# Mixture of experts: sixteen passes run into one another, and a quarter of one rounding moved from ScalarE to GpSimd

### What is the reference?

```python
def _more_forward(x, Wg, bg, W1, b1, W2, b2):      # B=4 S=512 H=128 F=512 E=4 R=4 TOPK=2
    b, s, h = x.shape
    cur = x
    for r in range(R):
        flat = cur.reshape(-1, h)
        logits = flat @ Wg[r] + bg[r]
        vals, idx = jax.lax.top_k(logits, TOPK)
        w = jax.nn.softmax(vals, axis=-1)
        cw = jnp.sum(jax.nn.one_hot(idx, E, dtype=flat.dtype) * w[..., None], axis=1)
        hmid = jax.nn.gelu(jnp.einsum('nh,ehf->enf', flat, W1) + b1[:, None, :])
        y = jnp.einsum('enf,efh->enh', hmid, W2) + b2[:, None, :]
        out = jnp.einsum('ne,enh->nh', cw, y)
        cur = cur + out.reshape(b, s, h)
    return cur
```

### Which lines change?

While a pass runs, TensorE now makes the logits of the next pass after its own first hidden group, and turns the next pass's weights after its fourth hidden group. The fourth output group and its gather move behind the next pass's first hidden group. VectorE and ScalarE follow that order. ScalarE leaves out the rounded gelu of every fourth chunk: GpSimd makes the high half from the full one, and VectorE waits for it. The turned weights get a PSUM bank of their own. The first and the last round stand outside the loop.

```diff
-        gate = Ring(c, nc, "gate", [psum[0]], 2 * B, 2 * B)
         hid = Ring(c, nc, "hid", psum[1:5], E * FC * B, E * FC * B)
         ye = Ring(c, nc, "ye", psum[5:7], E * B, E * B)
+        logit_bank, turn_bank = psum[0], psum[7]
+        lg_full, lg_free = sem("lg_full", c), sem("lg_free", c)
+        ct_full, ct_free = sem("ct_full", c), sem("ct_free", c)
+        hr_in = sem("hr_in", c)
+        N = R * B
         block = c.enter_context(nc.Block())
+
+        def rounds(eng, unit):
+
+            for b in range(B):
+                unit(0, b)
+            with eng.Fori(1, R - 1) as r:
+                for b in range(B):
+                    unit(r, b)
+            for b in range(B):
+                unit(R - 1, b)
+
+        def following(r, b):
+
+            if b + 1 < B:
+                return r, b + 1
+            if isinstance(r, int) and r == R - 1:
+                return None
+            return r + 1, 0
...
-                sp.wait_ge(gate.free[0], 2 * i + 2)
+                sp.wait_ge(ct_free, i + 1)
...
-                hidden(0)
-                hidden(1)
-                bank, q, full, free = gate_c.next()
-                pe.wait_ge(cw_done, i + 1)
-                for t in range(NT):
-                    last = nc.tensor.transpose(bank[0:E, t * P:(t + 1) * P], cw[:, t, :], ident)
-                last.then_inc(full, 1)
-                outputs(0)
-                hidden(2)
-                outputs(1)
-                hidden(3)
-                outputs(2)
-                outputs(3)
...
+            def unit(r, b):
+                nxt = following(r, b)
+                hidden(r, b, 0)
+                if nxt:
+                    logits(*nxt)
+                if b > 0:
+                    outputs(r, b - 1, E - 1)
+                elif not (isinstance(r, int) and r == 0):
+                    outputs(r - 1, B - 1, E - 1)
+                hidden(r, b, 1)
+                outputs(r, b, 0)
+                hidden(r, b, 2)
+                outputs(r, b, 1)
+                hidden(r, b, 3)
+                if nxt:
+                    turns(*nxt)
+                outputs(r, b, 2)
 
             pe.wait_ge(w_in, 6 * 16)
+            logits(0, 0)
+            pe.wait_ge(wl_in, 1)
+            turns(0, 0)
             pe.wait_ge(wl_in, 2)
-            body(0)
-            with pe.Fori(1, R) as r:
-                body(r)
+            rounds(pe, unit)
+            outputs(R - 1, B - 1, E - 1)
...
+            def hidden(r, b, e):
+                i = r * B + b
+                _, q, full, _ = of(ye, r, b, E, e)
+                wait(act, full, q)
+                for f in range(FC):
+                    bank, q, full, free = of(hid, r, b, E * FC, e * FC + f)
+                    act.wait_ge(full, q + 1)
+                    wait(act, hl_in, E * FC * i + FC * (e - 1) + f + 1)
+                    first = nc.scalar.activation(hf[:, f, :], bank[:, :], ACT.Gelu_apprx_tanh, bias=b1[:, e, f:f + 1])
+                    if f == FC - 1:
+                        first.then_inc(free, 1)
+                    else:
                         nc.scalar.activation(hh[:, e % 2, f, :], bank[:, :], ACT.Gelu_apprx_tanh,
                                              bias=b1[:, e, f:f + 1]).then_inc(free, 1)
...
-                hidden(0)
-                act.wait_ge(z_done, i + 1)
-                nc.scalar.activation(th[:, :, :], z[:, :, :], ACT.Tanh).then_inc(th_done, 1)
-                hidden(1)
-                bank, q, full, free = gate_c.next()
-                act.wait_ge(full, q + 1)
-                wait(act, cw_out, 16 * i)
-                nc.scalar.activation(cwT[:, :], bank[0:E, :], ACT.Copy).then_inc(free, 1)
-                hidden(2)
-                hidden(3)
...
+            def unit(r, b):
+                nxt = following(r, b)
+                hidden(r, b, 0)
+                hidden(r, b, 1)
+                if nxt:
+                    tanh(*nxt)
+                hidden(r, b, 2)
+                hidden(r, b, 3)
+                if nxt:
+                    move_weights(*nxt)
 
             act.wait_ge(w_in, 6 * 16)
             nc.scalar.activation(w1h[:, :, :], w1[:, :, :], ACT.Copy).then_inc(wh_in, 1)
             nc.scalar.activation(w2h[:, :, :, :], w2[:, :, :, :], ACT.Copy).then_inc(wh_in, 1)
-            body(0)
-            with act.Fori(1, R) as r:
-                body(r)
+            tanh(0, 0)
+            move_weights(0, 0)
+            rounds(act, unit)
...
+            def low(r, b, e):
+                for f in range(FC):
+                    _, q, _, free = of(hid, r, b, E * FC, e * FC + f)
+                    dve.wait_ge(free, q + 1)
+                    if f == FC - 1:
+                        dve.wait_ge(hr_in, E * (r * B + b) + e + 1)
+                    v.tensor_tensor(hl[:, e % 2, f, :], hf[:, f, :], hh[:, e % 2, f, :].bitcast(F32),
+                                    ALU.subtract).then_inc(hl_in, 1)
+
+            def gather(r, b, e):
+                i = r * B + b
+                ys = yT[:, b, 1:S + 1]
+                bank, q, full, free = of(ye, r, b, E, e)
+                dve.wait_ge(cb_in[e], 16 * i + 16)
+                dve.wait_ge(full, q + 1)
+                if e > 0:
+                    dve.wait_ge(acc_in, (E - 1) * i + e)
+                elif b > 0 or not (isinstance(r, int) and r == 0):
+                    dve.wait_ge(y_done, i)
+                v.scalar_tensor_tensor(out=part[:, :], in0=bank[:, :], scalar=b2[:, e:e + 1], in1=cb[:, e, :],
+                                       op0=ALU.add, op1=ALU.mult).then_inc(free, 1)
+                dve.wait_ge(free, q + 1)
+                if e + 1 < E:
+                    v.tensor_tensor(acc[:, :], ys if e == 0 else acc[:, :], part[:, :], ALU.add).then_inc(acc_in, 1)
+                else:
+                    v.tensor_tensor(ys, acc[:, :], part[:, :], ALU.add).then_inc(y_done, 1)
...
+                nxt = following(r, b)
+                low(r, b, 0)
+                if b > 0:
+                    gather(r, b - 1, E - 1)
+                elif not (isinstance(r, int) and r == 0):
+                    gather(r - 1, B - 1, E - 1)
+                if nxt:
+                    first_part, second_part = choose(*nxt)
+                    first_part()
+                low(r, b, 1)
+                gather(r, b, 0)
+                low(r, b, 2)
+                if nxt:
+                    second_part()
+                gather(r, b, 1)
+                low(r, b, 3)
+                gather(r, b, 2)
 
             dve.wait_ge(w_in, 6 * 16)
+            first_part, second_part = choose(0, 0)
+            first_part()
             dve.wait_ge(wh_in, 1)
             nc.vector.tensor_tensor(w1l[:, :, :], w1[:, :, :], w1h[:, :, :].bitcast(F32), ALU.subtract).then_inc(wl_in, 1)
             dve.wait_ge(wh_in, 2)
+            second_part()
             nc.vector.tensor_tensor(w2l[:, :, :, :], w2[:, :, :, :], w2h[:, :, :, :].bitcast(F32), ALU.subtract)\
                 .then_inc(wl_in, 1)
-            body(0)
-            with dve.Fori(1, R) as r:
-                body(r)
-            dve.wait_ge(y_done, R * B)
+            rounds(dve, unit)
+            gather(R - 1, B - 1, E - 1)
+            dve.wait_ge(y_done, N)
...
-            def unit(r, b):
+            def rounded(r, b, e):
+                _, q, _, free = of(hid, r, b, E * FC, e * FC + FC - 1)
+                pool.wait_ge(free, q + 1)
+                nc.gpsimd.tensor_tensor(hh[:, e % 2, FC - 1, :], hf[:, FC - 1, :], ones[:, 0:1].broadcast_to([P, S]),
+                                        ALU.mult).then_inc(hr_in, 1)
+
+            def inputs(r, b):
                 i = r * B + b
                 if not (isinstance(r, int) and r == 0):
                     pool.wait_ge(y_done, i - B + 1)
-                wait(pool, gate.full[0], 2 * (i - 1) + 1)
+                if not (isinstance(r, int) and r == 0 and b == 0):
+                    pool.wait_ge(lg_full, i + 1)
                 y = yT[:, b, 1:S + 1]
                 nc.gpsimd.tensor_tensor(yh[:, b % 2, :], y, ones[:, 0:1].broadcast_to([P, S]), ALU.mult).then_inc(y_in, 1)
                 pool.wait_ge(y_in, 2 * i + 1)
                 nc.gpsimd.tensor_tensor(yl[:, b % 2, :], y, yh[:, b % 2, :].bitcast(F32), ALU.subtract).then_inc(y_in, 1)
 
-            for b in range(B):
-                unit(0, b)
-            with pool.Fori(1, R) as r:
-                for b in range(B):
-                    unit(r, b)
+            def unit(r, b):
+                nxt = following(r, b)
+                rounded(r, b, 0)
+                rounded(r, b, 1)
+                if nxt:
+                    inputs(*nxt)
+                rounded(r, b, 2)
+                rounded(r, b, 3)
+
+            inputs(0, 0)
+            rounds(pool, unit)
```

(159 more changed lines are left out.)

22 lines of the change are left out of this document (removed).

### What does the profiler show before the change?

The page is one execution under the profiler, slowest core; times in us unless marked ns, Lnnn a source line. Parts: engine busy times, 40 slices in busy tenths (PEclk is TensorE's granted clock), DMA queues, the critical chain, the costliest instruction groups (busy, mean ns, idle before and its releaser), DMA issues. The chain is left out here.

```text
span 2865.5 us, 59670 instructions
## 1 busy us (share of the span) xinstructions
PE 2596.3 (91%) x17807; PEld 1956.4 (68%) x17807; DVE 2238.5 (78%) x4251; ACT 2128.1 (74%) x5666; POOL 1676.6 (59%) x1633
## 2 busy tenths in 40 slices
PE   6775999999999999999999999999998787898897
PEld 3553777777776777677777777677775476666766
DVE  4554988898887888888888888888884565777776
ACT  2441888988887888888888888888886244676675
POOL 1562877787776777787777777687774252101100
PEclk8896999999999999999999999999999898999999
DMA  2343000100001000100001000100000100110111
GB/s 92 132 153 119 7 7 5 50 14 14 6 6 47 21 6 6 48 13 13 6 6 47 22 5 6 48 13 13 6 6 1 47 1 2 44 45 30 44 44 44
DMA packets 70321, 88.88 MB, mean 31 GB/s; under 512 B 12665, under 2 KB 43179, under 8 KB 70123
## 3 DMA queue, kind: packets, MB, share of 16 engines
q1 hardware_dynamic: 70123, 86.99, 9.5%
HBM read 57.46 MB, written 20.05 MB: 27 GB/s over the span
## 5 line engine op out<-in xcount | busy, mean ns | idle before, releaser
L997 ACT ACTIVATE loc_ex<-loc_sm,loc_mx 128x160 f32<-128x160 f32 (+1 forms) x1536 | 624.4, 412 | 1.4 <-DVE loc_mx L1165 0.9
L1382 POOL TENSOR_TENSOR loc_ex<-loc_ex,loc_rr 128x1024 f32<-128x1024 f32 x192 | 363.6, 1893 | 274.5 <-DVE loc_rr L1139 273.6
L1345 POOL TENSOR_TENSOR loc_qk<-loc_qk,loc_t 128x512 f32<-128x512 f32 x384 | 476.2, 1266 | 26.0 <-DVE loc_t L1108 26.0
L1356 POOL TENSOR_TENSOR loc_qk<-loc_qk,loc_rn 128x512 f32<-128x512 f32 x384 | 398.4, 1068 | 157.3 <-DVE loc_rn L1090 157.3
L732 PE MATMUL banks<-loc_wh,loc_xh 128*128 128x512 f32 x576 | 292.1, 507 | 42.7 <-DVE loc_t L1108 24.8
L943 ACT ACTIVATE loc_sq<-banks 128x512 f32<-128x512 f32 x384 | 225.9, 595 | 129.3 <-PE banks L732 96.3
L1151 DVE TENSOR_TENSOR loc_sm<-banks,cst 128x960 f32<-128x960 f32 (+3 forms) x288 | 286.4, 994 | 21.5 <-PE banks L812 21.4
L960 ACT ACTIVATE loc_pT<-banks 128x512 f32<-128x512 f32 x384 | 226.7, 590 | 98.4 <-PE banks L744 98.4
L1165 DVE TENSOR_REDUCE loc_mx<-loc_sm 128x6 f32<-128x960 f32 (+3 forms) x288 | 287.1, 997 | 9.1
L997 ACT ACTIVATION_READ_ACCUMULATOR loc_ex<-loc_sm,loc_mx 128x1 f32 x1536 | 293.4, 191 | 0.0
L1106 DVE TENSOR_TENSOR loc_qk<-banks,loc_tab 128x512 f32<-128x512 f32 x384 | 263.7, 687 | 36.3 <-ACT loc_sq L943 31.4
(11 more groups left out here) (235 smaller groups left out, 6054.8 us busy)
## 6 DMA issues: line engine op xcount, KB each, us to landing
moe_spread<-expert_weights SPq DMA_DIRECT2D x64, 256.0 KB, 3.8
A_raw<-L_ffn_Wqkv SPq DMA_DIRECT2D x18, 512.0 KB, 4.0
qkv_high<-A_high SPq DMA_DIRECT2D x18, 512.0 KB, 2.7
qkv_low<-A_low SPq DMA_DIRECT2D x18, 512.0 KB, 2.9
loc_wh<-qkv_high SPq DMA_DIRECT2D x36, 256.0 KB, 3.0
loc_wl<-qkv_low SPq DMA_DIRECT2D x36, 256.0 KB, 3.5
loc_Vb<-loc_V SPq DMA_DIRECT2D x288, 32.0 KB, 1.9
loc_wo<-L_ffn_Wo SPq DMA_DIRECT2D x6, 512.0 KB, 4.2
```

What stands on the lines that cost most here:

```text
L997: last = nc.scalar.activation(ex[:, jt % 2, i, lo:W + P], sm[:, i // 2, i % 2, lo:W + P], ACT.Exp, bias=mx[:, jt % 2, i:i + 1], accum_out= ...
L1345: g.tensor_tensor(x, x, t2[:, s, :, :], ALU.add).then_inc(join_in.sem, 1)
L1356: g.tensor_tensor(x, x, rn[:, jn % 2, at:at + 8].unsqueeze(2).broadcast_to([P, 8, DH]), ALU.mult)\
L1382: g.tensor_tensor(e, e, inv.unsqueeze(2).broadcast_to([P, 8, P]), ALU.mult).then_inc(p_in.sem, 1)
```

### How fast was the old version?

| | before |
|---|---|
| median of three runs | 2859.31 us |
| the profiled execution | 2867.64 us |
| its span in the profile | 2865.5 us |
| busy over the span: PE, DVE, ACT, POOL | 91%, 78%, 74%, 59% |
| the sixteen passes | about 436 us of the span, from 2418.8 us on |
| mean granted TensorE clock in them | 0.99 |

### What did the forecast say?

The prediction took TensorE to pace the experts' stage, with no engine filling it. Closing its waits gains 73 us and 22 us come back: 2859 - 51 = 2808 us, range 2793 to 2834.

### Faster or slower?

The edit saved 1.8% of the run time.

The kernel takes 2807.36 us after the change (median of 4 runs, 2806.03 to 2811.57) against 2859.22 us before: a ratio of 0.9818, 95% interval 0.9801 to 0.9835, 52 us less. The profiled execution has a span of 2809.5 us.

The account below looks back on a forecast made before the run.

Parts of the forecast that it names:

- three recurring waits: TensorE's weight loads in the experts' stage: 22.8 us for hidden banks, 32.1 for low halves, 18.3 for routing weights.
- two terms: Experts' stage: 73 us gained by closing TensorE's waits, less 22 us lost to VectorE's slowing and a longer start.
- The size of the gain: Experts' stage: nearly all of TensorE's 73.2 us of waits, 4.6 us a pass, should go.
- The size of what comes back: Experts' stage: 18 us from VectorE slowed beside GpSimd plus 4 us for a longer start, 22 us.
- A longer start: Start of the experts' stage: 4 us lost.
- VectorE's loss beside GpSimd: VectorE's chain in each pass, slowed while GpSimd works: 1.1 us a pass, 18 us.
- The place of that loss: VectorE's chain is tightest where last gather, router and second expert's low halves follow each other, once a pass: 1.1 us.
- The rival that GpSimd's rounding lies fully in the path: Each expert's path, 64 times 1.34 us: 85 us lost against 73 gained, about 2871 us; slower given 0.05.

### Why was the prediction right, and where two of its sizes and one reading were off?

The prediction was 2808 us, and 2807 us were measured. The kernel is faster because TensorE, which paces the experts' stage, no longer stands still in the middle of its passes: the idle time of its weight loads in three recurring waits fell from 73.2 to 10.6 us, and the stage from 434.7 to 382.3 us. That mechanism was predicted. Its two terms were each too large, by 13 and 14 us, and cancelled, so a hit to 1 us is luck.

- **The main cause.** It said that TensorE lost its time in three recurring waits (22.8 us for banks, 32.1 us for low halves, 18.3 us for routing weights) and that other matmuls, put into the holes, would close them. That is what happened: with the new order alone, and ScalarE rounding everything, 1.3 us of the 73.2 us were left, in the last pass, and the ratio to before was 0.9778, better than the change's 0.9818. What it did not see is that putting the router ahead is hardly needed: with only the fourth expert's output group put behind the next pass's first hidden group, and the router left in its pass, the ratio was 0.9792. The next pass's first hidden group gives the fourth expert's low halves time, and the deferred group stands between the first and the second hidden group, so that ScalarE can empty banks and the router can finish. With only the router ahead the ratio was 0.9878.
- **One reading was wrong: the 32.1 us were not all for low halves.** In each pass of the kernel before, TensorE went on 0.78 us after the last low half and 0.12 us after VectorE's gather of the second expert, which frees the PSUM bank of the fourth output: about 12 us of the 32.1 us. That gather stood behind the fourth expert's low halves; the change puts it ahead of them, a third move that the prediction did not name. Where the fourth output still follows the third in its own pass, the last pass of the new order with ScalarE rounding everything, the wait is 1.26 us in place of 2.02. The ratio 0.9878 with only the router ahead holds this part too. With the fourth output deferred, no run takes the gather back, so what it adds there is not shown.
- **The size of the gain: 73.2 us said, about 60 us found.** With the new order alone the stage went from 434.7 to 374.8 us, 59.9 us. The idle time of weight loads overstates what TensorE loses, because a weight load already counts as waiting while the matmul ahead of it still runs (2.02 against 1.62 us at one fourth output): the matmuls themselves stood idle only 5.8 us for banks, 25.8 us at the fourth output and 11.7 us for the routing weights, 43.3 us in all. What was won lies between the two sums.
- **The size of what comes back: 22 us said, about 8 us found.** A longer start was put at 4 us; the first hidden matmul came 8.9 us after the layer norm's last write before and 9.5 us after, 0.6 us. VectorE's loss beside GpSimd was put at 1.1 us a pass, 18 us; taking GpSimd's rounding out shortened the stage by 7.5 us (382.3 to 374.8), under half a microsecond a pass.
- **The place of that loss was right.** It was foreseen where the last gather, the router and the second expert's low halves follow each other. There TensorE's one remaining recurring wait stands, some 0.6 us before the second expert's output group, with the four low halves taking 4.19 us where they took 2.50 us before. It takes GpSimd's rounding and its splitting of the next pass's input together: without the rounding that wait was gone, and with the split moved one rounding later it was gone as well (10.6 us fell to 1.9 us, all in the last pass), but 18.6 us appeared at the routing weights.
- **The rival that GpSimd's rounding lies fully in the path did not come about.** It put 85 us on the rounding; 7.5 us were found. In other orders the rounding cost more: in the old order it alone made the kernel 1.75% slower, the stage by 51.6 us, and with the router ahead but the fourth output in its own pass it made the stage 438.0 us long in place of 400.2 and ate the whole gain (ratio 1.001 in place of 0.9878). The deferred output group is what hides most of it.
- **The relief of ScalarE brought nothing.** It took 64 gelus, 46 us added up and 34 us of ScalarE's busy time, off an engine for which TensorE no longer waited in the new order. The change is faster in spite of this half: without it the kernel took 2801.5 us where the kernel before took 2865.0.

The contention itself has a page in the Trainium skill. "SBUF — State Buffer", section "Who interferes with whom", states that a VectorE operation with two SBUF inputs contends with a GpSimd operation that reads SBUF, and that the second to issue blocks until the first is finished, while a VectorE operation with at most one SBUF input (outside the two-port modes) does not contend. The traces agree: in the changed kernel VectorE's gather, with one tensor in PSUM and one in SBUF, took 736 to 754 ns in all 64 cases, while the subtraction of two SBUF tensors took from 676 to 1532 ns; and with the split one rounding later a 128x16 product of two SBUF tensors that met GpSimd's operation ended with it, after 1.24 us in place of 0.16.

### What carries over to other kernels?

When a pipeline is drained at the end of each pass, move the last dependent matmul group behind the first independent one of the next pass; look first for the one group that fills several holes, before the whole schedule is rewritten. Ask of every piece of work that is moved off an engine whether anybody waits for that engine; if not, the move can only cost: here 7.5 us of latency and contention. Where a wait stands for several things, compare its end with the end of each of them: a wait put down to one operation can end with the next one in the same queue. Here the sum of idle weight loads, 73.2 us, was more than closing the waits brought (59.9 us), and the idle time of the matmuls, 43.3 us, was less.

### What did the runs show of the hardware that was not expected?

- Longer waits can cost twice. In the old order with GpSimd's rounding, where TensorE's weight loads waited up to 2.8 and 2.9 us at two places of a pass, the granted clock fell to 0.93 over the stage, and stretches of matmuls at 1.2 GHz (0.43 us apart in place of 0.23) followed many of the waits. With waits of up to 2.0 us, as before the change, it stayed at 1.00, and with up to 2.2 us, in the change without the deferred output, too. Of the 52 us lost in that stage 33 us are put down to the clock by its mean, and 26 us by the count of matmuls 0.40 to 0.46 us apart.
- Contention between VectorE and GpSimd strikes small operations hardest for their size: a 128x16 operation of 0.16 us took 1.24 us. In the kernel before it was two 128x64 router operations that paid (718 and 747 ns in the mean, against about 220 ns for their like); a schedule can choose who pays, and should choose a place where nobody waits.
